# A DLRM tower on one core: three high slots, one unit split further, one split part moved between engines

**Profiler page.** One profiled execution on the slowest core, in us unless ns is written; L12 is line 12 of the kernel. 1 busy time (PEld: TensorE's weight loads), 2 busy tenths in 40 slices (PEclk: granted clock), 3 DMA queues, 4 the chain that ended last, 5 costly groups with the idle time before them and its releaser, 6 DMA issues.

```text
span 2093.4 us, 23482 instructions
## 1 busy us (share of the span) xinstructions
PE 2055.0 (98%) x7116; PEld 1311.5 (63%) x7116; DVE 2027.9 (97%) x784; ACT 1590.7 (76%) x4938; POOL 1329.1 (63%) x450
## 2 busy tenths in 40 slices
PE   3999999999999999999999999999999999999999
PEld 1666666666666666666666666666666666666664
DVE  4999999999999999999999999999999999999992
ACT  2778778778778778778778778778778778778774
POOL 4667667667667667667667667667667667666210
PEclk9999999999999999999999999999999999999999
DMA  6787677777677677677777677777776677677640
GB/s 192 181 198 163 173 188 161 173 188 161 172 190 160 172 188 161 173 189 161 173 188 160 173 189 159 174 190 156 175 190 157 174 191 156 174 191 157 165 89 1
DMA packets 163520, 351.98 MB, mean 168 GB/s; under 512 B 24609, under 2 KB 84769, under 8 KB 163266
## 3 DMA queue, kind: packets, MB, share of 16 engines
q1 hardware_dynamic: 155202, 342.09, 68.1%
q0 software_dynamic: 8192, 8.40, 1.6%
HBM read 187.34 MB, written 12.59 MB: 96 GB/s over the span
## 4 chain that ended last, share of the span: by engine, by line
PE 92%; DVE 3%; issue 2%; DMA 1%; ACT 1%; POOL 1%; SPq 0%; DVEq 0%; POOLq 0%; ACTq 0%
PE out L594 89%; DVE prods L491 2%; PE out L667 1%; DVE low L518 1%; DMA gathered<-table,idx_now 1%; PE out L714 1%; POOL gathered L427 1%; DMA hid<-act 0%; ACT out L801 0%; PE out L703 0%; PE out L717 0%; PE out L696 0%; PE spare L703 0%; PE spare L696 0%; ACT prod_hi L763 0%
## 5 line engine op out<-in xcount | busy, mean ns | idle before, releaser
L594 PE MATMUL out<-prods,w_sb 128*128 128x512 f32 (+1 forms) x2304 | 998.9, 574 | 33.3 <-DVE prods L499 21.2
L436 POOL TENSOR_TENSOR low<-prods,prod_hi 128x1536 fp32r<-128x1536 f32 x125 | 474.3, 3794 | 605.6 <-ACT prod_hi L763 605.6
L491 DVE TENSOR_TENSOR prods<-rot,hid 128x4096 f32<-128x4096 f32 x193 | 851.2, 4410 | 5.2 <-DMA hid<-act 5.2
L427 POOL DMA_INDIRECT gathered<-table,idx_now x256 | 785.7, 3069 | 60.0 <-issue 53.0
L594 PEld LDWEIGHTS out<-prods,w_sb 128*128 128x128 f32 x2304 | 433.2, 190 | 433.0 <-issue 361.3
L518 DVE TENSOR_TENSOR low<-prods,prod_hi 128x2304 fp32r<-128x2304 f32 (+3 forms) x320 | 630.8, 1972 | 2.1 <-ACT prod_hi L765 2.0
L765 ACT CAST prod_hi<-prods 128x2304 fp32r<-128x2304 f32 (+3 forms) x320 | 515.9, 1612 | 139.3 <-PE out L594 103.9
L594 PE MATMUL out<-prod_hi,w_hi 128*128 128x512 f32 (+1 forms) x1536 | 616.7, 469 | 3.0 <-DVE low L518 2.8
L491 DVE TENSOR_TENSOR prods<-rot,spare 128x4096 f32<-128x4096 f32 x126 | 555.2, 4406 | 5.4 <-ACT spare L777 5.4
L594 PE MATMUL out<-low,w_hi 128*128 128x512 f32 (+1 forms) x1536 | 489.3, 386 | 0.0
L763 ACT CAST prod_hi<-prods 128x1536 fp32r<-128x1536 f32 x125 | 197.2, 1578 | 302.9 <-PE out L594 300.2
(11 more groups left out here) (54 smaller groups left out, 513.6 us busy)
## 6 DMA issues: line engine op xcount, KB each, us to landing
rot<-xs SPq DMA_DIRECT2D x256, 512.0 KB, 7.3
hid<-act SPq DMA_DIRECT2D x128, 512.0 KB, 7.8
hid<-act SPq DMA_DIRECT2D x256, 256.0 KB, 7.7
base<-xs SPq DMA_DIRECT2D x64, 512.0 KB, 6.3
xs<-gathered SPq DMA_DIRECT2D x64, 128.0 KB, 7.0
stack<-turn_hi SPq DMA_DIRECT2D x124, 64.0 KB
stack<-turn_lo SPq DMA_DIRECT2D x124, 64.0 KB
gathered<-table,idx_now POOLq DMA_INDIRECT x256, 7.5
```

The source lines that it names most:

```text
L427: nc.gpsimd.indirect_dma_start(out=gathered[g][:, s * D:(s + 1) * D], out_offset=None, in_=table, in_offset=bass.IndirectOffsetOnAxis(ap=i ...
L436: nc.gpsimd.tensor_tensor(low_prod[sslot][:, c], split_prod[sslot][:, c], prod_hi[slot][:, c].bitcast(fp32), ALU.subtract).then_inc(far_lo ...
L491: nc.vector.tensor_tensor(prod[sslot], tiles[:, :, :], factor.to_broadcast([P, NT, N]), ALU.mult).then_inc(prod_ready, 1)
L594: return nc.tensor.matmul(acc[:, at_col:at_col + z.shape[-1]], w, z, start=start, stop=stop)
```

**Old kernel.**

| What | Value |
|---|---|
| time, median of 3 runs | 2095.55 us (2094.05 to 2095.7) |
| time of the profiled execution | 2095.21 us |
| its span | 2093.4 us |
| TensorE busy | 2055.0 us, 98% |
| VectorE busy | 2027.9 us, 97% |
| ScalarE busy | 1590.7 us, 76% |
| GpSimd busy | 1329.1 us, 63% |
| a block, from one turn matmul on the chain of waits to the next (1023.42 to 1054.85) | 31.43 us |
| VectorE's idle time in any group of instructions, 1000 to 1322 us | 0.0 us |
| mean granted clock of TensorE | 0.997 |

**Computes.**

```python
def _cin_layer(h, x0, W, b):
    z = einsum('bhd,bmd->bhmd', h, x0).reshape(bsz, H * M, d)   # all products of rows
    return relu(einsum('bcd,oc->bod', z, W) + b[None, :, None])

e = stack([tbl_f[ids[:, f]] for f in range(32)], axis=1)
out0 = _cin_layer(e, e, W0, b0)                  # 32*32 products -> 128 rows
direct1 = _cin_layer(out0[:, :64], e, W1, b1)    # 64*32 products -> 128 rows
z = sum(concat([out0[:, 64:], direct1], axis=1), axis=-1)
h = relu(concat([z, dense_ctx], axis=1) @ W_top1 + b_top1)
y = relu(h @ W_top2 + b_top2) @ W_top3
```

**Patch.** A third high slot, all three sized 2560 columns; unit (1,1) is split over 2560 columns, not 2304; GpSimd's part of (1,0) is 1792 columns, not 1536, and waits for the half-turn's low half of block c + 2; `turn_hi`, `turn_lo` and `act0` become single buffers, with the waits that go with it; the gathers read their indices from `rows` directly, so the copies into `idx_now` are gone.

```diff
-RING = 2
+RING = 3
...
-SPLIT_COLS = {(0, 0): 4 * BANK, (1, 0): 5 * BANK, (1, 1): 9 * BANK // 2, (1, 2): 9 * BANK // 2, (1, 3): 5 * BANK}
+SPLIT_COLS = {(0, 0): 4 * BANK, (1, 0): 5 * BANK, (1, 1): 5 * BANK, (1, 2): 9 * BANK // 2, (1, 3): 5 * BANK}
-FAR_COLS = {(1, 0): 3 * BANK, (1, 3): 7 * BANK // 2}
+FAR_COLS = {(1, 0): 7 * BANK // 2, (1, 3): 7 * BANK // 2}
...
-        idx_now = [sb(f"idx_now{g}", [P, 4], i32) for g in range(2)]
...
-        prod_hi = [sb(f"prod_hi{u}", [P, NS * N], f32r) for u in range(RING)]
+        prod_hi = [sb(f"prod_hi{u}", [P, max(SPLIT_COLS.values())], f32r) for u in range(RING)]
...
-        turn_hi = [sb(f"turn_hi{b}", [P, CN], f32r) for b in range(2)]
-        turn_lo = [sb(f"turn_lo{b}", [P, CN], f32r) for b in range(2)]
+        turn_hi = [sb("turn_hi", [P, CN], f32r)] * 2
+        turn_lo = [sb("turn_lo", [P, CN], f32r)] * 2
...
-        act0 = [sb(f"act0_{b}", [HID, N]) for b in range(2)]
+        act0 = [sb("act0", [HID, N])] * 2
...
-            def pick(k, g):
-
-                nc.gpsimd.tensor_copy(idx_now[g][:, :], rows[:, bass.ds(k * 4, 4)]).then_inc(idx_ready, 1)
...
-                    pool.wait_ge(idx_ready, k + 1)
-                if last == 4 and c + 1 < NB:
-                    wait(pool, gather_done[1 - g], (nth_of(c + 1, j, 2) - 1) * 64)
-                    pick(k + 1, 1 - g)
...
-                        in_offset=bass.IndirectOffsetOnAxis(ap=idx_now[g][:, s:s + 1], axis=0),
+                        in_offset=bass.IndirectOffsetOnAxis(ap=rows[:, 4 * k + s:4 * k + s + 1], axis=0),
...
                 if is_far(c, (1, 0)):
+                    if c + 2 < NB:
+                        pool.wait_ge(turn_lo_ready, at(c + 2, j) - DIRECT + 1)
                     far_low(at(c, j), *slots(c, 1), (1, 0))
...
-                wait(dve, stack_loaded, (k - DIRECT - 1) * 64)
+                wait(dve, stack_loaded, (k - DIRECT) * 64)
...
-                wait(act, stack_loaded, (k - DIRECT - 1) * 64)
+                wait(act, stack_loaded, (k - DIRECT) * 64)
...
-                if not (isinstance(nth, int) and nth == 1):
+                if k > 0:
                     for h in range(NHT):
-                        act.wait_ge(hid_loaded[b][h], (nth - 1) * HID_DMAS[h] * 16)
+                        act.wait_ge(hid_loaded[1 - b][h], ((k - 1) // 2 + 1) * HID_DMAS[h] * 16)
```

More of the change, by code:

```diff
@@ L194, in build_tower @@
         rows_ready = sem("rows_ready")
-        idx_ready = sem("idx_ready")
         gather_done = [sem(f"gather_done{g}") for g in range(2)]
@@ L439, in _ @@
             pool.wait_ge(rows_ready, 1)
-            pick(0, 0)
             gather(0, None)
```

**Outcome.** Run time went up by 3.6%.

The changed kernel takes 2171.39 us (2171.16 to 2172.11) where the kernel before takes 2095.26 us (2094.05 to 2095.7): a ratio of 1.0365, 95% interval 1.0347 to 1.0383. It is 76 us slower; the forecast was 2081 us. The profiled execution took 2172.11 us, its span is 2170.3 us.

What follows compares the result with a forecast made beforehand. VectorE was taken to bound the kernel, without idle time in steady blocks of 31.43 us. 2095.5 less 13 us (0.21 us in each of 63 blocks) less 1 us for index copies gave 2081 us, between 2075 and 2092 us.

Steps and rivals of the forecast that it cites:

- exclude each other for whole instructions: VectorE and GpSimd, both operands in SBUF: read as exclusive for whole instructions; a product from PSUM runs beside GpSimd unharmed.
- give back 0.21 us a block: Low part of (1,0): GpSimd's part ends before it starts, giving back 0.21 us in each of 63 blocks, 13 us.
- 1 us for the index copies: Opening of the kernel: the index copies vanish, perhaps 1 us saved.
- at 1004.4: GpSimd's part of (1,0): starts at 1000.21, its 1792 columns take 4.08 us, to about 1004.4, before the low part starts.
- the sum: Whole kernel: 2095.5 - 13 - 1 = 2081 us, with VectorE's columns breaking even.
- The forecast's way to the slower side: GpSimd's (1,3) asks 0.64 us before (1,2)'s low part ends; VectorE stalls, blocks grow 0.64 - 0.21 us: 2122 us; slower: 0.11.

**Why the prediction was wrong.**

The main cause: the three gathers of embedding rows that GpSimd issues behind its part of (1,0), which is its share of the subtraction that makes that unit's low part. In every second block of the changed kernel the first of them does not get through while VectorE works on operands in SBUF; it takes 15.6 us (I call such a gather held). GpSimd's part of (1,3) then starts 3.41 us into the product that it should run beside, and VectorE's low part of (1,3) waits for it, 3.92 us in place of 0.94 us. There are 30 such gathers, at 2.96 us each, 89 us; less the 13 us that the change gives back, that is the 76 us by which the changed kernel is slower. With those three gathers left out, so that three quarters of the embedding rows are not loaded from block 4 on, and all else of the change kept, the kernel took 2082.17 us, against 2171.39 us with them and 2095.72 us for the kernel before in the same run.

- **The forecast read that VectorE and GpSimd exclude each other for whole instructions when both have their operands in SBUF.** For the subtractions that was right. GpSimd's part of (1,3) that asked 0.66 us before VectorE's low part of (1,2) was over waited for it (4.59 us in place of 4.05 us), and the low part kept its 2.54 us; a low part that finds GpSimd at work stands until that is over (3.92 us in place of 0.94 us). The Trainium skill, "SBUF — State Buffer", section "Summary: rules for kernel authors", states this for a VectorE instruction with two inputs in SBUF beside a GpSimd instruction that reads SBUF: the second one to issue fully blocks until the first finishes. For these subtractions the trace agrees, by the numbers just given.
- **The forecast let the third high slot and the wait for the half-turn give back 0.21 us a block.** That was right: blocks without a held gather take 31.22 us where they took 31.43 us, the low part of (1,0) takes 0.94 us for 768 columns where 1024 took 1.42 us, and the run without the three gathers came out 13.6 us below the kernel before. The sum had 13 us for this and 1 us for the index copies; the 1 us is not shown, as the kernel before without its copies took 2094.32 us, a ratio of 0.9995 (0.9986 to 1.0005). By the forecast's own figures GpSimd's part of (1,0) would end at 1004.29 and not at 1004.4, which changes nothing in the sum.
- **The forecast's way to the slower side was that GpSimd's part of (1,3), asking earlier, makes VectorE stand still.** It did not come about: GpSimd waited for VectorE and not the other way round. With that part held until VectorE's low part of (1,2) was done, the changed kernel still took 2166.36 us.
- **The step that failed is the sum: it has no term for the three gathers behind GpSimd's part of (1,0).** The change moves them, from a start 0.28 us into VectorE's product of (1,2) to the start of the low part of (1,0), and the forecast names only the index copies, which vanish. The kernel before already had rows to ask about:

```profile
1006.09 5.00 POOL L427 DMA_INDIRECT gathered<-table,idx_now  x1 [0.16 <-issue]
1011.39 2.12 POOL L427 DMA_INDIRECT gathered<-table,idx_now  x1 [0.30 <-issue]
1013.81 4.03 POOL L427 DMA_INDIRECT gathered<-table,idx_now  x1 [0.30 <-issue]
```

The shortest gather of that trace takes 0.94 us, and each of these three ends 0.89 to 0.95 us after VectorE starts its next instruction (1010.14, 1012.61, 1016.95): they waited for VectorE, and only 1.71 us of GpSimd's time was left before its part of (1,3). That they wait was there to be read. That one could be passed over four times running was shown by no row of the kernel before, and 30 such cases cost 89 us, six times what the change gives.

What makes a gather held is not settled. Each of these is out as the sole reason:

- That the gathers read the large index tile: the kernel before without its copies reads it and had no held gather (2094.32 us), and copies that nobody read, made ahead of GpSimd's part of (1,0), left five of 30 (2091.26 us).
- The start of the gather in VectorE's order: with 1536 columns for GpSimd one was held that starts 0.74 us into the low part of (1,0) (2150.6 us). With the gathers put 0.35 us into the next product 47 were held (2221.92 us), though the kernel before has them 0.28 us into it and none held.
- GpSimd's 1792 columns at (1,0): with 1536 there were 30 held gathers too.
- TensorE's late release of a product slot, about 0.3 us before VectorE is free in the blocks with a held gather: with less for TensorE it came 1.2 us before, and 26 were held (2168.25 us). With the copies that nobody read it came 0.3 us before in 50 blocks that had no held gather.
- The early start of GpSimd's part of (1,3): with that part held off, 29 gathers were held (2166.36 us), and with the copies that nobody read it asked early in 50 blocks that had no held gather.
- Which of the two buffers a gather fills, which alternates with the blocks: with the part of (1,3) held off, the held gathers pass from the even to the odd blocks within one run.

The third slot, the wait for the half-turn, the 2560 columns of (1,1) and the single buffers were not undone one by one, so which of them, alone or together, brings the gathers into that state stays open.

Gathers here wait behind VectorE's `tensor_tensor` with two inputs in SBUF: 4.02 us and 15.64 us against 0.94 us beside a product that reads PSUM. The Trainium skill, "SBUF — State Buffer", section "SBUF: two separate sides", says that GpSimd cannot write the descriptors of a DMA it issues while VectorE runs an operation in a two-port performance mode. The Trainium skill, "SBUF — State Buffer", section "Who interferes with whom", reports that a `tensor_tensor` of VectorE did not stall a DMA, and infers that it takes only the read side of the shared ports while writing descriptors needs the write side. For the gathers of this case the measurement differs from that, and decides. Which step of the gather it is that waits, no run here shows.

**What to carry to other kernels.**

An engine with room to spare on the page may have none in its order: before moving its work, list every instruction behind it, and ask of each what it waits for in its new place. Here gathers on GpSimd that take 0.94 us alone waited on VectorE for up to 15.6 us. Look for durations of one operation that spread (0.94 to 5.00 us for gathers of one size in the kernel before): here the spread was waiting, and it grew when the order shifted. And a correlation in one trace names no cause: in the changed kernel the early start of GpSimd's part of (1,3) came ahead of a held gather in 29 of 29 blocks, and the run that took it away still had 29 held gathers.

**What the runs showed that was not expected.**

- A gather takes 0.94 us beside a VectorE product that reads PSUM. One that meets VectorE at work on two operands in SBUF mostly ends 0.90 us after VectorE's next instruction starts. A held one in the changed kernel is passed over at four such starts and ends 0.91 us after the next product from PSUM starts.
- The changed kernel has 30 held gathers among 256, in every second block, and all its executions lie within 1 us. With a copy of four index columns put ahead of GpSimd's part of (1,0) there were three, at places with no pattern, and executions of that one program lay between 2085.38 and 2106.3 us, and one at 2133.19 us.
- A GpSimd copy of four columns took 0.18 us while VectorE had a product from PSUM in hand, 1.19 us beside a low part in the kernel before, and 3.74 us beside a product from two operands in SBUF; the two long ones ended with VectorE's instruction.
